# An AdaLN block of two layers on one core: weights in four parts, the flag compared sooner, transposes a tile later

**Profiler page.** The page is one execution under the profiler, slowest core; times in us unless marked ns, Lnnn a source line. Parts: engine busy times, 40 slices in busy tenths (PEclk is TensorE's granted clock), DMA queues, the critical chain, the costliest instruction groups (busy, mean ns, idle before and its releaser), DMA issues. The chain is left out here.

```text
span 601.3 us, 10256 instructions
## 1 busy us (share of the span) xinstructions
PE 535.4 (89%) x3740; PEld 440.3 (73%) x3740; DVE 407.5 (68%) x1059; ACT 329.7 (55%) x587; POOL 190.0 (32%) x237
## 2 busy tenths in 40 slices
PE   5489999899989999899999999999998629999993
PEld 3468767776767788697888888888887517888873
DVE  5896968796686857476968677776959253567632
ACT  4878777766667886566555445555541013443440
POOL 3412220240020021133646372735535221233211
PEclk9789999999999999899999999999999768999997
DMA  8400000000040000000000000000000000000101
GB/s 315 113 1 2 1 0 1 1 2 0 1 145 26 1 1 1 1 2 1 1 1 3 1 1 1 3 1 1 2 0 3 1 0 0 20 17 19 35 19 35
DMA packets 10657, 11.68 MB, mean 19 GB/s; under 512 B 720, under 2 KB 9360, under 8 KB 10352
## 3 DMA queue, kind: packets, MB, share of 16 engines
q1 hardware_dynamic: 9552, 10.50, 5.2%
q10 hardware_dynamic: 1056, 0.52, 0.3%
HBM read 8.92 MB, written 2.10 MB: 18 GB/s over the span
## 5 line engine op out<-in xcount | busy, mean ns | idle before, releaser
L1063 PE MATMUL bank<-ffn_g_hi,w_hi 128*128 128x512 f32 x288 | 116.8, 406 | 0.1
L1064 PE MATMUL bank<-ffn_g_lo,w_hi 128*128 128x512 f32 x288 | 114.0, 396 | 0.0
L1310 DVE TENSOR_TENSOR_SCAN att_decay<-bank,norm_out 128x512 f32<-128x512 f32 x64 | 77.6, 1214 | 34.0 <-PE bank L1616 34.0
L612 DVE TENSOR_TENSOR ffn_g_lo<-ffn_full,ffn_g_hi 128x512 fp32r<-128x512 f32 x96 | 67.2, 700 | 28.7 <-ACT ffn_full L851 27.4
L1624 PEld LDWEIGHTS bank<-att_qT,h_full 128*128 128x128 f32 x512 | 66.0, 191 | 5.6 <-issue 2.0
L1624 PE MATMUL bank<-att_qT,h_full 128*128 128x128 f32 x512 | 68.0, 276 | 0.6 <-DVE att_state L1334 0.6
L1063 PEld LDWEIGHTS bank<-ffn_g_hi,w_hi 128*128 128x128 f32 x288 | 54.3, 189 | 13.9 <-DVE ffn_g_lo L612 2.2
L1064 PEld LDWEIGHTS bank<-ffn_g_lo,w_hi 128*128 128x128 f32 x288 | 54.3, 188 | 11.7
L1504 ACT COPY att_qT<-bank 128x512 f32<-128x512 f32 x64 | 37.4, 588 | 44.5 <-PE bank L170 41.1
L851 ACT ACTIVATE ffn_full<-bank,cols 128x512 f32<-128x512 f32 x64 | 44.6, 697 | 26.8 <-PE bank L1064 22.0
L1318 DVE TENSOR_TENSOR att_prob<-bank,att_decay 128x512 f32<-128x512 f32 x64 | 42.8, 668 | 22.1 <-issue 20.7
(11 more groups left out here) (226 smaller groups left out, 1241.1 us busy)
## 6 DMA issues: line engine op xcount, KB each, us to landing
w_raw<-in_w_all SPq DMA_DIRECT2D x2, 1152.0 KB, 9.4
out<-lora_res SPq DMA_DIRECT2D x8, 256.0 KB, 2.3
x<-in_x SPq DMA_DIRECT2D x3, 512.0 KB, 11.8
stage<-in_sel SPq DMA_DIRECT2D x1, 640.0 KB, 7.5
v_raw<-in_v_all SPq DMA_DIRECT2D x1, 576.0 KB, 5.9
x<-in_x ACTq DMA_DIRECT2D x2, 256.0 KB, 3.3
w_raw<-in_w_all SPq DMA_DIRECT2D x1, 512.0 KB, 4.8
gain_attn<-in_WqT SPq DMA_DIRECT2D x1, 512.0 KB, 3.2
```

Source lines behind the costliest of these rows:

```text
L612: dve.tensor_tensor(lo, full[j % 4][:, :], hi.bitcast(F32), ALU.subtract).then_inc(low, 1)
L1063: pe.matmul(acc, w[0], x[0], start=start, stop=False)
L1064: return pe.matmul(acc, w[0], x[1], start=False, stop=stop)
L1310: dve.tensor_tensor_scan(decay[at % ND][:, :], bank("decay", b, k)[:, :], ident4[:, :], 0.0, ALU.mult, ALU.add).then_inc(decay_ready, 1)
```

**Starting point.**

| | us |
|---|---|
| median of 3 runs (lowest, highest) | 605.44 (604.17, 606.7) |
| profiled execution, its own time | 603.37 |
| its span | 601.3 |
| PE busy in the span | 535.4 (89%) |
| DVE busy | 407.5 (68%) |
| ACT busy | 329.7 (55%) |
| POOL busy | 190.0 (32%) |

**Reference program.**

```python
x = L0_attn_x
mod = (_silu(L0_c) @ L0_wmod).reshape(L0_c.shape[0], 6, 1, -1)
sa, ca, ga, sb, cb, gb = (mod[:, 0], mod[:, 1], mod[:, 2], mod[:, 3], mod[:, 4], mod[:, 5])
...
h = _layernorm(x, axis=-1) * (1 + ca) + sa
x = x + ga * _L0_attn_ref(h, ...)   # xp = h @ Wp + bp; scan over time; @ C; @ Wo + bo; + h; layernorm
h = _layernorm(x, axis=-1) * (1 + cb) + sb
x = x + gb * _L0_ffn_ref(h, ...)
...

def _L0_ffn_ref(x, w1_w, w1_s, w2_w, w2_s, h1_w, h1_s, h2_w, h2_s, w3_w, w3_s):
    h = jax.nn.silu(_tlin(x, w1_w, w1_s)) * _tlin(x, w2_w, w2_s)
    h = jax.nn.gelu(_tlin(h, h1_w, h1_s), approximate=False)
    h = jax.nn.gelu(_tlin(h, h2_w, h2_s), approximate=False)
    return _tlin(h, w3_w, w3_s)
```

**Change tried.** The weights come in four transfers instead of three, each with a sum of its own; the first sum moves ahead of the two `spread` copies on ScalarE. The copies of `cw` move from ScalarE to VectorE. The compare of the flag moves ahead of the moments of tile 0, and the second set of modulations behind them. TensorE runs 13 products of ones at its start. The first two steps of pair 0 are done in `first_tiles`: four high products as soon as the high half of h is there, then the four low ones. The bias adds of batches 2 and 3 move behind the rescaling of their z on GpSimd. In the loop the transposes of the next pair move one step of j later (15 to 16; 17 and 18 to 18 and 19), with the work behind them, the second normalisation comes a step earlier (20 to 19), and the copy of u moves from j = 23 into the next pair's layer of gates.

```diff
--- before.py
+++ after.py
@@ -257,8 +257,8 @@
     PAIRS = B // SLOTS
     CUTS = (0, 1024, 1792, 2560, 3328, 4096, 4864, WCOLS)
     PIECES = len(CUTS) - 1
-    PARTS = (0, 1024, 3328, WCOLS)
-    PART = (0, 1, 1, 1, 2, 2, 2)
+    PARTS = (0, 1024, 3328, 4864, WCOLS)
+    PART = (0, 1, 1, 1, 2, 2, 3)
     SUMS = len(PARTS) - 1
     STRIPS = 2 * SD
     SPREAD = ("gain_attn0", "bias_attn0", "gain_attn1", "gain_ffn1")
@@ -334,7 +334,7 @@
         spread_ready = sem("spread_ready")
         w_high, w_summed, w_flagged = sem("w_high"), sem("w_summed"), sem("w_flagged")
         h_ready, u_ready, scanned, znormed, biased, gained, updated = sem("ssm_h_ready"), sem("ssm_u_ready"), sem("ssm_scanned"), sem("ssm_znormed"), sem("ssm_biased"), sem("ssm_gained"), sem("ssm_updated")
-        in_normed, centred = sem("ssm_in_normed"), sem("ssm_centred")
+        in_normed, centred, ffn_h_high = sem("ssm_in_normed"), sem("ssm_centred"), sem("ffn_h_high")
         att_h_ready = sem("early_h_ready")
         ffn_h_ready, h_low = sem("ffn_h_ready"), sem("ffn_h_low")
         gate_ready, product_ready, gelu_ready, high, low = sem("ffn_gate_ready"), sem("ffn_product_ready"), sem("ffn_gelu_ready"), sem("ffn_high"), sem("ffn_low")
@@ -356,7 +356,7 @@
 
         def setup_uses():
             return [(("mod", 0), 0), (("cw", 0), 2), (("gap", 0), 3), (("flip", 0), 6), (("flip", 1), 7), (("u", 0), 1),
-                    (("spread", 0), 4), (("spread", 1), 5), (("z", 0), 2), (("mod", 1), 5), (("z", 1), 3), (("flag", 0), 0)]
+                    (("spread", 0), 4), (("spread", 1), 5), (("z", 0), 2), (("z", 1), 3), (("mod", 1), 5), (("flag", 0), 0)]
 
         def loop_uses():
             uses, ring = [(("ffn", 0), 6)], 0
@@ -379,10 +379,10 @@
                         uses.append((("z", 2 * i + 2 + j - 8), 4 + j - 8))
                     if i == 0 and j in (11, 12):
                         uses.append((("spread", j - 9), 6 + j - 11))
-                    if i < 2 and j == 15:
+                    if i < 2 and j == 16:
                         uses.append((("flip", 2 * i + 4), 6))
-                    if i < 3 and j in (17, 18):
-                        uses.append((("ffn", 2 * i + 2 + j - 17), 7 - (j - 17)))
+                    if i < 3 and j in (18, 19):
+                        uses.append((("ffn", 2 * i + 2 + j - 18), 7 - (j - 18)))
                     if i < 2 and j == 21:
                         uses.append((("flip", 2 * i + 5), 7))
                     if i < 2 and j == 23:
@@ -460,8 +460,8 @@
                 sp.dma_start(r["cols"][:, :], d["cols"]).then_inc(loaded_cols, 16)
                 load_w(0)
                 load_x(1)
-                load_w(1)
-                load_w(2)
+                for k in (1, 2, 3):
+                    load_w(k)
                 sp.dma_start(wmod[:, 0, 3:6, :], d["wmod"][:, 0, 3:6, :]).then_inc(loaded_later, 16)
                 sp.dma_start(wmod[:, 1, :, :], d["wmod"][:, 1, :, :]).then_inc(loaded_later, 16)
                 load_x(2)
@@ -627,19 +627,22 @@
                     dve.tensor_tensor(b_gap[:, :], rows[:, R_BP:R_BP + 1], bank("gap", 0)[0:STRIPS, 0:1], ALU.subtract).then_inc(gap_ready, 1)
                     dve.wait_ge(gap_ready, 1)
                     dve.tensor_tensor(b_bias[:, :], b_gap[:, :], rows[:, R_B:R_B + 1], ALU.mult).then_inc(bias_ready, 1)
+                    dve.wait_ge(cleared, 3)
+                    for s in slots:
+                        at = slice(s * SD, (s + 1) * SD)
+                        dve.tensor_copy(cw[at, s, :], bank("cw", 0)[at, 0:D]).then_inc(cw_ready, 1)
                     moments_in(2)
-                    dve.wait_ge(cleared, 3)
                     dve.wait_ge(lam_ready, 1)
                     scan(0)
                     moments_in(3)
                     moments_out(0)
                     centre(0)
+                    update_centred(0)
+                    dve.wait_ge(mm, full_at("flag", 0))
+                    dve.tensor_scalar(r["w_inexact"][:, :], bank("flag", 0)[0:1, 0:1], 0.0, None, ALU.is_gt).then_inc(w_flagged, 1)
+                    moments_ffn(0)
                     dve.wait_ge(mm, full_at("mod", 1))
                     modulations(2, 8, bank("mod", 1))
-                    update_centred(0)
-                    moments_ffn(0)
-                    dve.wait_ge(mm, full_at("flag", 0))
-                    dve.tensor_scalar(r["w_inexact"][:, :], bank("flag", 0)[0:1, 0:1], 0.0, None, ALU.is_gt).then_inc(w_flagged, 1)
                     moments_out(1)
                     apply_ffn(0)
                     centre(1)
@@ -661,7 +664,7 @@
                             if j == 6:
                                 scan(1)
                         else:
-                            if j == 2 and i < 3:
+                            if j == 3 and i < 3:
                                 scan(i + 1)
                             if j in (4, 7):
                                 add(2 * (i - 1) + (j == 7))
@@ -682,8 +685,8 @@
                                 moments_ffn(e + j - 13)
                             if j in (15, 16):
                                 apply_ffn(e + j - 15)
-                            if j in (19, 20):
-                                low_h(e + j - 19)
+                            if j in (20, 21):
+                                low_h(e + j - 20)
                         if i < 2 and j in (11, 17):
                             moments_in(e + 2 + (j == 17))
                         if i == 3:
@@ -741,10 +744,14 @@
                 rescale(n_ffn, 1)
                 for i in range(3):
                     e = 2 * i + 2
-                    for b in (e, e + 1):
-                        add_bias(b)
+                    if i:
+                        for b in (e, e + 1):
+                            add_bias(b)
                     for b in (e, e + 1):
                         rescale_shift(n_out, b)
+                    if i == 0:
+                        for b in (e, e + 1):
+                            add_bias(b)
                     if i < 2:
                         rescale_shift(n_in, e + 2)
                     for b in (e, e + 1):
@@ -819,7 +826,7 @@
                         act.wait_ge(mm, full_at("yflip", b - 4))
                     if b == 0:
                         act.wait_ge(mod_ready, 6)
-                    modulate(act, r, h[s][0][:, :], bank("ffn", b)[:, :], 0, 2, b)
+                    modulate(act, r, h[s][0][:, :], bank("ffn", b)[:, :], 0, 2, b).then_inc(ffn_h_high, 1)
                     modulate(act, r, hf[s][:, :], bank("ffn", b)[:, :], 0, 2, b).then_inc(ffn_h_ready, 1)
 
                 def bring_y(b):
@@ -860,16 +867,12 @@
                     act.wait_ge(mod_ready, 3)
                     bring_h(0)
                     bring_h(1)
-                    act.wait_ge(mm, full_at("cw", 0))
-                    act.wait_ge(cleared, 3)
-                    for s in slots:
-                        at = slice(s * SD, (s + 1) * SD)
-                        act.copy(cw[at, s, :], bank("cw", 0)[at, 0:D]).then_inc(cw_ready, 1)
                     act.wait_ge(bias_ready, 1)
                     bring_u(0)
+                    sum_piece(0)
                     for k in range(2):
                         spread(k)
-                    for k in range(SUMS):
+                    for k in range(1, SUMS):
                         sum_piece(k)
                     high_piece(0)
                     for b in (2, 3):
@@ -892,8 +895,11 @@
                                 high_piece(3)
                             if j == 6:
                                 bring_u(1)
-                        elif j == 4:
-                            bring_y(2 * i - 1)
+                        else:
+                            if j == 1 and i < 3:
+                                bring_u(i + 1)
+                            if j == 4:
+                                bring_y(2 * i - 1)
                     round_product(i, N0 - 1)
 
                 prepare()
@@ -910,15 +916,13 @@
                         if i < 3:
                             if j in (11, 12):
                                 normalise_z(e + j - 11)
-                            if j in (18, 19):
-                                bring_ffn(e + j - 18)
+                            if j in (19, 20):
+                                bring_ffn(e + j - 19)
                         if i < 2:
-                            if j in (14, 20):
-                                normalise(e + 2 + (j == 20))
-                            if j in (16, 22):
+                            if j in (14, 19):
+                                normalise(e + 2 + (j == 19))
+                            if j in (17, 22):
                                 bring_h(e + 2 + (j == 22))
-                            if j == 23:
-                                bring_u(i + 2)
                         if i == 2:
                             if j == 21:
                                 act.wait_ge(loaded_l1, 48)
```

(37 more changed lines are left out.)

**Outcome.** New time over old: 0.989, so faster.

The changed kernel takes 599.14 us (597.35 to 601.36, 4 runs) against 606.07 us for the kernel before beside it: a ratio of 0.989, interval 0.9846 to 0.9933. Timed again it took 598.48 us against 605.18 us, a ratio of 0.9902 (0.9881 to 0.9922). So it is 1.0 to 1.1% faster, 6.7 to 6.9 us.

What follows compares the result with a forecast made beforehand. The prediction took a full VectorE to bound the start and TensorE's waits for tiles to cost the loop. Start 2.4 plus loop 3.2 less adds 0.4 gave 5.2 us: 605.44 to 600.2 us, range 597 to 603.8.

Steps and rivals of the forecast that it cites:

- The compare and the branch: At the start: flag compare at about 21.1 us, first transpose at about 25.6; of 1.8 us sooner only part counts.
- The bias adds: At the start: moving two GpSimd adds behind the second pair's moments frees 1.9 us in tile 1's normalisation on VectorE.
- The start in all: Start: VectorE's first product at about 31.2 us instead of 33.58; the 2.4 us go through to the end.
- The loop: Pairs 0 to 2: delayed tiles fill 6.5 us of TensorE waits with products; half counted, 3.2 us.
- The adds' price in the loop: In the loop: the moved bias adds, now beside a filled VectorE, give back 0.4 us.
- The other side: Start and loop: adds cost 1.9 us again, u's copy delays gates, 0.5 us stays: 605 us; within 0.5% had 0.18.

**Why the prediction was right.**

The forecast was 600.2 us, 5.2 us below before; the two timings gave 6.9 and 6.7 us. By the traces 3.0 us of the gain lie at the start, 2.4 in the loop and 1.0 behind it. The main cause is the start: TensorE's first hidden product comes at 42.0 us on the mean of two traces instead of 45.1. Of these 3.0 us, 0.8 lie ahead of VectorE's first scan and 2.3 behind it. The largest piece shown there is one normalisation on VectorE, which took 3.05 us beside two adds on GpSimd and takes 1.11 us without them. Alone, the edits of the start made the kernel 3.2 us faster and those of the loop 5.5; together they give less than the sum.

The mechanisms that the forecast named are there. That start and loop came to 5.4 us in the traces where it had 5.2 is partly luck: a term that it lacked and one that was too small offset each other, as told below.

- **The compare and the branch (forecast: compare at 21.1 us, transpose at 25.6, and only part of 1.8 us counts).** They came at 21.13 and 25.74. From the end of the compare to the first transpose TensorE needs 4.45 us before and 4.46 after, so what moved is the branch's begin. That price is not quite fixed: in 13 of the 14 traces it is 4.4 to 4.8 us, and in the second trace of the kernel before 5.9. With the compare put back alone, the transpose came 1.47 us later, but the first hidden product only 0.61: the low half of h and tile 1 have waits of their own on VectorE.
- **The bias adds (forecast: 1.9 us freed).** 3.05 us became 1.11, and with the adds put back alone 3.03; the first hidden product then came 3.0 us later behind the scan, with a longer stretch at half clock in it. The forecast's largest term is right, though it is not the same in every run: in the second trace of the kernel before, the branch came so late that the normalisation met only the end of the adds and took 2.07 us. By the Trainium skill, SBUF — State Buffer, "Who interferes with whom", a VectorE `tensor_scalar` in its two-port mode, or any VectorE instruction with two inputs in SBUF, contends with a GpSimd instruction that reads SBUF. The traces agree in kind: `tensor_scalar` went from 1.11 to 3.05 us, and an update with two such inputs from 1.14 to 2.14 us when an add was moved beside it. Which mode the `tensor_scalar` ran in no row shows.
- **The start in all (forecast: VectorE's first product at 31.2 us, 2.4 us sooner).** The mechanism is right, the size varies by run: 31.95 and 30.78 us in two traces of the same kernel. The forecast took 0.7 us of sooner VectorE work for granted; in the first trace tile 1's update moved by 0.06 us (26.75 against 26.81). Behind the scan it even came later, 13.0 us instead of 12.6, since VectorE waited for the flag's product and the modulations had moved out of an idle place into its queue. In the second trace the scan was 1.15 us sooner, and the first hidden product with it: both traces need 28.8 us from the one to the other, against 30.0, 31.3 and 32.1 in three traces with the old start.
- **The loop (forecast: half of 6.5 us of waits, 3.2, less 0.4).** 2.4 us measured against 2.8, and with the edits of the loop alone 3.3 against 3.2. The half was a count with no row behind it, so that it fits is luck, and its place was wrong: pair 2 gave 1.9 us, and pairs 0 and 1 0.3 and 0.2. There the wait of 1.5 and 1.7 us ahead of the first transpose went, but that ahead of the second grew from 0.5 to 1.6 and 1.8 us: its normalisation, now a step sooner, stands on ScalarE 2.0 and 2.2 us idle for GpSimd's shift, with the activations queued behind it. (In pair 0 most of that growth is the adds' price, below.) Before the gates that follow, the wait for VectorE's products is 0.6 us instead of 0.2 in pairs 1 and 2, which now have the copy of u and, a step later, the scan in that layer, and still 0.2 in pair 3, which has neither; the two were not tried apart.
- **The adds' price in the loop (forecast: 0.4 us).** It is 0.9: pair 0 took 54.1 us with the adds in front and 55.0 with them in the loop. There a subtraction on VectorE took 1.78 us beside them instead of 0.69, the moments of the second tile came 0.9 us later behind the first hidden product, and so did GpSimd's shift: TensorE's wait ahead of the second transpose was 0.69 us with the adds in front and is 1.56 with them moved. But the adds are not dear by themselves. With the loop's old order the same moved adds cost nothing (55.3 us in pair 0 with and without), as the normalisation came a step later there and did not wait for the shift. That is the term that was mis-sized, by half a microsecond, and the forecast missed that it hangs on another edit.
- **What the sum had no term for.** First, the split of the first two steps into high and low products. Without it alone the first hidden product came 30.3 us behind the scan instead of 28.8. Some 0.4 of these 1.5 us may be the clock's, an estimate: without the products of ones alone the half clock lasted as long behind the scan (22 us in both) and the first hidden product came after 29.2. So the 2.4 us of compare and adds would not have gone through to the end by themselves. Second, the stretch behind the loop: the second layer took 358.2 and 358.6 us before, 358.0 and 356.8 after, with not an instruction of it changed. That follows the granted clock: the short stretch has no fall to half speed at the end of the loop, the others have one of 3.4 us. Whether the new order makes that fall rarer is open: 3 of 3 traces with the old loop have it, 6 of 11 with a new one. The mean clocks of the timed executions point that way (none of 48 with the old loop is above 0.963, 8 of 36 with a new one are), but they count every fall of an execution together.
- **The other side (605 us) did not come.** Two of its mechanisms are there, the adds' price with 0.9 us and the later gates with 0.3 us in each of two pairs, but they were not large enough to eat the start.

More was to be had where the waits had come back: with the second transposes a step later too, their normalisation where it had been, and the projection behind the pair's y, the loop took 190.5 us and the kernel 593.11 us, a ratio of 0.9788 (0.9762 to 0.9814) to the kernel before. The projection's move alone gave 2.4 of these 5.9 us: ScalarE scaled y, loaded its table and started the gates 1.2 us sooner behind the first hidden product.

Not tried apart: the four transfers of the weights with the sooner first sum, and the copies of `cw` on VectorE. The shares of the start can't be added up: put back alone, the adds cost 3.0 us behind the scan, the split 1.5 and the compare 0.6, more than the whole start gained.

**What to carry to other kernels.**

A wait that is filled with a later step often comes back at the next meeting point of the same engines: look for the following transpose, copy and gate in the same pair before counting the wait as won. Before an operation is moved on GpSimd, read what VectorE does in the place where it lands: the same 1.27 us add costs a 128x512 normalisation 1 us, and a centring that reads the accumulator memory nothing. And a delay there counts only if something waits behind it: here the moved adds cost 0.9 us in one order of the loop and nothing in the other. Cut traces into stages at events that the program fixes; here the loop repeats to 0.05 us from run to run, and the start and the end don't, so that one trace settles a stage of which the total time says little. Where a stage varies, measure it from an event inside it: from the scan on, the new start repeats to 0.02 us.

**What the runs showed of the hardware.**

The start of one and the same kernel varies by over a microsecond with the clock. View of the windows of the whole change's two traces (stretch, its length, busy us of the engines, granted clock, DMA share, GB/s), the first trace and then the second:

```profile
9.00:12.30 3.30, 3.00 (x8) 1.07 (x8) 3.03 (x20) 1.10 (x2) 0.00 (x0) 0.50 1.01 409
```

```profile
9.00:12.30 3.30, 3.21 (x14) 1.41 (x15) 3.03 (x21) 1.70 (x3) 0.00 (x0) 1.00 0.98 396
```

In the first the clock is at 1.2 GHz while the projection of the first pair runs (granted 0.50), in the second at 2.4 GHz (1.00); the scan behind it starts at 13.78 and 12.63 us. Both had the same 13 products of ones ahead of it, and of ten traces with them six had that fall: their scans start at 13.8 to 14.2 us, those of the other four at 12.6 to 12.9, and without the products at 13.2. By the Trainium skill, TensorE: Matmul & The Clock Gate, "Part 1: The HAM clock gate", the count of products that run at the low clock differs between runs of the same kernel; these two traces agree. So products of ones to raise the clock were worth nothing that could be timed here (0.9902 with them, 0.9903 without).

A centring on VectorE with one input in the accumulator memory took 1.12 us beside a bias add, as it did without. An update of the same size with both inputs in SBUF took 2.14 us beside one and 1.14 without. That is not all there is to it: the normalisation has one tile as its input and was held up by the adds as well (3.05 us instead of 1.11).
